# Overflow tiles in a free lane of every round, four of them on weights already on chip

**Trace summary.** The page is one execution under the profiler, slowest core; times in us unless marked ns, Lnnn a source line. Parts: engine busy times, 40 slices in busy tenths (PEclk is TensorE's granted clock), DMA queues, the critical chain, the costliest instruction groups (busy, mean ns, idle before and its releaser), DMA issues.

```text
span 147.9 us, 2768 instructions
## 1 busy us (share of the span) xinstructions
PE 125.2 (85%) x1015; PEld 79.4 (54%) x1015; DVE 69.4 (47%) x252; ACT 59.1 (40%) x180; POOL 31.0 (21%) x62
## 2 busy tenths in 40 slices
PE   4999689999699896998979987899969943799980
PEld 4986446679554395643968866363522520125630
DVE  0569864553749648487478367880402000011003
ACT  4256956223559517497085740150130030000331
POOL 5005897000000000000000004387577200000000
PEclk9999999999999999999999999999999997589999
DMA  3999999999999991000007400079999999996000
GB/s 98 321 361 415 419 417 421 417 421 423 426 419 421 419 410 71 0 0 0 0 0 186 100 0 0 4 279 368 419 414 426 425 414 421 420 424 250 9 0 35
DMA packets 8284, 38.72 MB, mean 262 GB/s; under 512 B 968, under 2 KB 3280, under 8 KB 4432
## 3 DMA queue, kind: packets, MB, share of 16 engines
q1 hardware_dynamic: 5680, 22.30, 39.1%
q0 software_dynamic: 2304, 15.73, 26.1%
q10 hardware_dynamic: 288, 0.54, 1.0%
HBM read 38.43 MB, written 0.13 MB: 261 GB/s over the span
## 4 chain that ended last, share of the span: by engine, by line
PE 49%; ACT 15%; DMA 13%; DVE 12%; issue 4%; POOL 4%; POOLq 1%; DVEq 0%; ACTq 0%
DMA w1w<-in_w,w_row 13%; ACT attn L558 10%; PE scores_ps L887 7%; PE gates_ps L914 5%; PE gates_ps L679 4%; PE scores_ps L705 4%; PE gates_ps L672 4%; PE bank L721 4%; POOL w1w L486 3%; PE gates_ps L741 3%; PE bank L642 3%; PE scores_ps L647 2%; PE bank L741 2%; PE bank L679 2%; ACT rh_nn L574 2%
## 5 line engine op out<-in xcount | busy, mean ns | idle before, releaser
L558 ACT ACTIVATE attn<-scores_ps,neg_max,r_ctx 128x64 f32<-128x64 f32 x48 | 18.7, 422 | 5.9 <-DVE neg_max L1037 5.9
L887 PE MATMUL scores_ps<-w1w,aw 128*32 128x512 f32 x88 | 15.4, 641 | 5.8 <-DMA w1w<-in_w,w_row 5.4
L1270 DVE TENSOR_TENSOR gw_area<-scores_ps,ctx_t 128x512 f32<-128x512 f32 x8 | 5.3, 688 | 26.3 <-PE scores_ps L887 26.3
L483 POOL TENSOR_TENSOR ctx_t<-euler,ctx_t 128x8 f32<-128x8 f32 x1 | 1.7, 1677 | 63.5 <-DVE ctx_t L1207 63.5
L914 PE MATMUL gates_ps<-w1w,attn 128*32 128x256 f32 x240 | 14.6, 381 | 0.0
L721 PE MATMUL bank<-ctx_area,attn 128*64 128x257 f32 x96 | 13.6, 396 | 0.8 <-DVE attn L1045 0.5
L705 PE MATMUL scores_ps<-ctx_t,aw 128*64 128x256 f32 x96 | 12.3, 388 | 1.4 <-ACT ctx_t L530 1.4
L887 PEld LDWEIGHTS scores_ps<-w1w,aw 128*32 128x32 f32 x88 | 3.2, 115 | 15.9 <-issue 10.7
L914 PEld LDWEIGHTS gates_ps<-w1w,attn 128*32 128x32 f32 x240 | 7.8, 110 | 6.0 <-issue 1.2
L558 ACT ACTIVATION_READ_ACCUMULATOR attn<-scores_ps,neg_max,r_ctx 128x1 f32 x48 | 10.7, 222 | 0.0
L456 POOL TENSOR_SCALAR ctx_area<-ctx_area,r_ctx 128x256 f32<-128x256 f32 x16 | 8.3, 540 | 9.8 <-PE gates_ps L665 9.8
(11 more groups left out here) (221 smaller groups left out, 225.4 us busy)
## 6 DMA issues: line engine op xcount, KB each, us to landing
w1w<-in_w SPq DMA_DIRECT2D x16, 1024.0 KB, 25.4
ctx_area<-in_ctx SPq DMA_DIRECT2D x4, 512.0 KB, 7.8
gw_area<-in_gru_w SPq DMA_DIRECT2D x2, 768.0 KB, 9.8
ctx_t<-in_b SPq DMA_DIRECT2D x8, 128.0 KB, 3.2
aw<-in_attn_w ACTq DMA_DIRECT2D x1, 512.0 KB, 4.4
rowv<-in_rows SPq DMA_DIRECT2D x1, 260.0 KB, 10.6
aw<-in_attn_w SPq DMA_DIRECT2D x1, 256.0 KB, 8.7
w1w<-in_w,w_row POOLq DMA_INDIRECT x10, 17.3
```

What stands on the lines that cost most here:

```text
L558: last = act.activation(attn[:, t, b, :], s_turned(g)[:, t - g * GT, b, :], ACT.Exp, bias=neg_max[:, t, b:b + 1], scale=r_ctx[:, t, b:b + ...
L887: last = pe.matmul(h_ps[n][l * CAP:(l + 1) * CAP, :], xg[:, c, o:o + CAP], w1_at[q, l][:, c * FF + n * 512:c * FF + (n + 1) * 512], start= ...
```

**Old kernel.**

| what | value |
|---|---|
| median of 3 runs | 148.74 us (148.22 to 148.99) |
| the profiled execution | 149.61 us |
| its span in the profile | 147.9 us |
| TensorE matmul busy | 125.2 us (85%) |
| GpSimd's transfer queue | 2304 packets, 15.73 MB, 26.1% of 16 engines' span |
| chain that ended last | PE 49%, ACT 15%, DMA 13%, DVE 12% |

**Computes.**

```python
w = jax.nn.softmax(xf @ Wg + bg, axis=-1)
top_w, top_idx = jax.lax.top_k(w, 2)
top_w = top_w / (top_w.sum(axis=-1, keepdims=True) + EPS_GATE)
cw = jnp.zeros((T, 8), xf.dtype).at[jnp.arange(T)[:, None], top_idx].add(top_w)
for e in range(8):                      # W1[e] 256x1024, W2[e] 1024x256
    h = jax.nn.gelu(xf @ W1[e] + b1[e], approximate=False)
    out = out + cw[:, e:e + 1] * (h @ W2[e] + b2[e])
# then a layer norm of out, with gamma and beta, added to x
```

**Change tried.** Every round now keeps lane 0 for an overflow tile, and lanes 1 to 3 for base tiles: rounds 0 and 1 hold the base tiles of experts 0 to 5, and lanes 1 and 2 of round 2 those of experts 6 and 7. The first four overflow tiles stand in lane 0 of the four rounds; TensorE loads the expert's number into a register and reads the weights in `w1w2` at that offset. The other three overflow tiles stand in lane 3 of round 2 and lanes 1 and 3 of round 3, and their six matrices are gathered; lane 2 of round 3 stays empty. The bias rows of lane 0 in rounds 0 and 1 are gathered too. The sums and the small transposes change their places in TensorE's order.

```diff
...
@@ -220,18 +222,17 @@
         ahead = sb("ahead", [P, P])
 
         W = C * FF
-        w1_at = {(q, l): w1w2[:, q * LANES + l, 0:W] for q in range(BASE_ROUNDS) for l in range(LANES)}
-        w2_at = {(q, l): w1w2[:, q * LANES + l, W:2 * W] for q in range(BASE_ROUNDS) for l in range(LANES)}
-        spill_w1 = [ctx_area[:, 0:W], ctx_area[:, W:2 * W], gw_area[:, 0:W], fold_area[:, 0:W]]
-        for j in range(SPILL):
-            at = (BASE_ROUNDS + j // LANES, j % LANES)
-            if j < LANES:
-                w1_at[at], w2_at[at] = spill_w1[j], w1w2[:, j, 0:W]
-            else:
-                w1_at[at], w2_at[at] = w1w2[:, j - LANES, W:2 * W], w1w2[:, j, 0:W]
+        ctx_0, ctx_1 = ctx_area[:, 0:W], ctx_area[:, W:2 * W]
+        gw_0, fold_0 = gw_area[:, 0:W], fold_area[:, 0:W]
+        home = {(e // 3, 1 + e % 3): e for e in range(E)}
+        fetched = {(2, 3): 0, (3, 1): 1, (3, 3): 2}
+        w1_at = {at: w1w2[:, e, 0:W] for at, e in home.items()}
+        w2_at = {at: w1w2[:, e, W:2 * W] for at, e in home.items()}
+        w1_at.update({(2, 3): ctx_0, (3, 1): gw_0, (3, 3): fold_0})
+        w2_at.update({(2, 3): ctx_1, (3, 1): gw_0, (3, 3): ctx_0})
 
         def lanes(q):
-            return [l for l in range(LANES) if (q, l) in w1_at]
+            return [l for l in range(1, LANES) if (q, l) in w1_at] + [0]
 
         aw_flat = aw[:, :, :, :].rearrange("p w c d -> p (w c d)")
         xg = aw_flat[:, 0:C * SLOTS].rearrange("p (c s) -> p c s", c=C)
...
@@ -413,10 +415,11 @@
                 sp.dma_start(w1w2[:, e, W:2 * W], w2[e * P:(e + 1) * P, :]).then_inc(expert_in[e], 16)
 
             sp.wait_ge(slots_back, 1)
-            for q in range(BASE_ROUNDS):
-                for l in range(LANES):
+            for q in range(2):
+                for l in range(1, LANES):
+                    e = home[q, l]
                     sp.dma_start(bias[q][l * CAP:(l + 1) * CAP, :],
-                                 b1[q * LANES + l:q * LANES + l + 1, :].to_broadcast([CAP, FF])).then_inc(bias_in[q], 16)
+                                 b1[e:e + 1, :].to_broadcast([CAP, FF])).then_inc(bias_in[q], 16)
 
             sp.wait_ge(fin_ready, 1)
             sp.dma_start(out[:, :], fin[:, :]).then_inc(out_done, 16)
...
@@ -485,22 +498,22 @@
             def gather(dst, table, row):
                 return pool.indirect_dma_start(dst, None, table[:, :], bass.IndirectOffsetOnAxis(ap=row, axis=0))
 
+            pool.wait_ge(rows_ready, 1)
+            for q in range(2):
+                gather(bias[q][0:CAP, :], b1, b1_row[0:CAP, q:q + 1]).then_inc(free_bias_in[q], 16)
             pool.wait_ge(rows_ready, 2)
-            for j in range(LANES):
-                gather(w1_at[BASE_ROUNDS, j], w1, w_row[:, j:j + 1]).then_inc(spill_w1_in[j], 16)
+            gather(w1_at[2, 3], w1, w_row[:, 0:1]).then_inc(spill_w1_in[0], 16)
             pool.wait_ge(h_ready, 2)
-            gather(bias[0][:, :], b1, b1_row[:, 0:1]).then_inc(bias_in[2], 16)
-            pool.wait_ge(up_done, 2)
-            for j in range(LANES):
-                gather(w2_at[BASE_ROUNDS, j], w2, w_row[:, j:j + 1]).then_inc(spill_w2_in[j], 16)
-            pool.wait_ge(y_raw, 1)
-            for j in range(LANES, SPILL):
-                gather(w1_at[BASE_ROUNDS + 1, j - LANES], w1, w_row[:, j:j + 1]).then_inc(spill_w1_in[j], 16)
+            gather(bias[0][:, :], b1, b1_row[:, 2:3]).then_inc(bias_in[2], 16)
+            gather(w2_at[2, 3], w2, w_row[:, 0:1]).then_inc(spill_w2_in[0], 16)
+            gather(w1_at[3, 1], w1, w_row[:, 1:2]).then_inc(spill_w1_in[1], 16)
+            gather(w1_at[3, 3], w1, w_row[:, 2:3]).then_inc(spill_w1_in[2], 16)
             pool.wait_ge(h_ready, 4)
-            gather(bias[1][:, :], b1, b1_row[:, 1:2]).then_inc(bias_in[3], 16)
-            pool.wait_ge(up_done, 4)
-            for j in range(LANES, SPILL):
-                gather(w2_at[BASE_ROUNDS + 1, j - LANES], w2, w_row[:, j:j + 1]).then_inc(spill_w2_in[j], 16)
+            gather(bias[1][:, :], b1, b1_row[:, 3:4]).then_inc(bias_in[3], 16)
+            pool.wait_ge(up_done, 6)
+            gather(w2_at[3, 3], w2, w_row[:, 2:3]).then_inc(spill_w2_in[2], 16)
+            pool.wait_ge(up_done, 8)
+            gather(w2_at[3, 1], w2, w_row[:, 1:2]).then_inc(spill_w2_in[1], 16)
 
         CONSTS = 4
 
@@ -625,10 +638,12 @@
                 act.activation(xg[:, :, q * P:(q + 1) * P], xg_ps[q].rearrange("p (c s) -> p c s", c=C), ACT.Copy)\
                    .then_inc(xg_ready, 1)
             gelu(0)
+            copy_y(0)
+            gelu(1)
             act.wait_ge(gw_turned, 1)
             act.activation(g_turned, g_t_ps, ACT.Copy).then_inc(gw_t_ready, 1)
-            copy_y(0)
-            for q in range(1, ROUNDS):
+            copy_y(1)
+            for q in range(2, ROUNDS):
                 gelu(q)
                 copy_y(q)
             deviation(4)
@@ -872,6 +887,17 @@
                                      g_all[:, q * P:(q + 1) * P], start=(c == 0), stop=True, skip_group_check=True)
                 last.then_inc(xg_raw, 1)
 
+            free = {}
+
+            def load_free(q):
+                free[q] = pe.value_load(free_e[0:1, q:q + 1], min_val=0, max_val=E - 1)
+
+            def weights(q, l, second, columns):
+                if l == 0:
+                    o = W if second else 0
+                    return w1w2[:, bass.ds(free[q], 1), o + columns.start:o + columns.stop].rearrange("p e f -> p (e f)")
+                return (w2_at if second else w1_at)[q, l][:, columns]
+
             def up(q):
                 pe.wait_ge(xg_ready, q + 1)
                 for n in range(2):
@@ -879,13 +905,19 @@
                         pe.wait_ge(h_ready, 2 * (q - 1) + n + 1)
                     for c in range(C):
                         for l in lanes(q):
-                            if n == 0 and c == 0 and q < BASE_ROUNDS:
-                                pe.wait_ge(expert_in[q * LANES + l], 32)
-                            if n == 0 and c == 0 and q >= BASE_ROUNDS:
-                                pe.wait_ge(spill_w1_in[(q - BASE_ROUNDS) * LANES + l], 16)
+                            if q == 0 and n == 0 and c == 0:
+                                if l == 0:
+                                    for e in range(3, E):
+                                        pe.wait_ge(expert_in[e], 32)
+                                    pe.wait_ge(free_known, 1)
+                                    load_free(0)
+                                else:
+                                    pe.wait_ge(expert_in[home[q, l]], 32)
+                            if n == 0 and c == 0 and (q, l) in fetched:
+                                pe.wait_ge(spill_w1_in[fetched[q, l]], 16)
                             o = q * P + l * CAP
                             last = pe.matmul(h_ps[n][l * CAP:(l + 1) * CAP, :], xg[:, c, o:o + CAP],
-                                             w1_at[q, l][:, c * FF + n * 512:c * FF + (n + 1) * 512],
+                                             weights(q, l, False, slice(c * FF + n * 512, c * FF + (n + 1) * 512)),
                                              start=(c == 0), stop=(c == C - 1), skip_group_check=True)
                     last.then_inc(up_done, 1)
 
@@ -909,10 +941,10 @@
                     if f % 4 == 0:
                         pe.wait_ge(gelu_done, 2 * q + f // 4 + 1)
                     for l in lanes(q):
-                        if f == 0 and q >= BASE_ROUNDS:
-                            pe.wait_ge(spill_w2_in[(q - BASE_ROUNDS) * LANES + l], 16)
+                        if f == 0 and (q, l) in fetched:
+                            pe.wait_ge(spill_w2_in[fetched[q, l]], 16)
                         last = pe.matmul(y_ps[q % 2][l * CAP:(l + 1) * CAP, :], h_t[:, f * P + l * CAP:f * P + (l + 1) * CAP],
-                                         w2_at[q, l][:, f * D:(f + 1) * D], start=(f == 0), stop=(f == FC - 1),
+                                         weights(q, l, True, slice(f * D, (f + 1) * D)), start=(f == 0), stop=(f == FC - 1),
                                          skip_group_check=True)
                 last.then_inc(y_raw, 1)
 
...
@@ -932,9 +964,12 @@
             gather(0)
             up(0)
             for q in range(1, ROUNDS):
+                load_free(q)
                 gather(q)
             turn_h(0)
             up(1)
+            down(0)
+            turn_h(1)
             pe.wait_ge(cw_ready, 1)
             pe.transpose(cw_t_ps, cw[:, :], ident[:, :]).then_inc(cw_turned, 1)
             pe.wait_ge(gw_ready, 1)
@@ -942,22 +977,20 @@
             for q in range(ROUNDS):
                 last = pe.transpose(g_t_ps[:, q * P:(q + 1) * P], g_weighted[:, q * P:(q + 1) * P], ident[:, :])
             last.then_inc(gw_turned, 1)
-            down(0)
-            turn_h(1)
             up(2)
             pe.wait_ge(cw_t_ready, 1)
+            down(1)
+            turn_h(2)
             pe.wait_ge(b2_in, 16)
```

(72 more changed lines are left out.)

**Estimate beforehand.** Transfers were taken to bound the mixture of experts. The gain was bounded at 10.8 us; about 4 us for bias, last matrix, register loads and addressing came off, leaving 7 and a forecast of 141.5 us, range 137.5 to 145.5.

**After the run.** New time over old: 0.9356, so faster.

The changed kernel takes 139.29 us (median, 138.46 to 139.6) against 148.87 us for the kernel before on the same chip: 9.58 us less, a ratio of 0.9356 with a 95% interval of 0.9299 to 0.9413. Medians count every execution, and some of the old kernel's were slower than the rest, while the ratios and their intervals compare fast executions alone. The prediction was 141.5 us, with a range of 137.5 to 145.5.

A forecast was written before the change was run, and what follows sets the result against it.

The forecast's parts named there:

- The transfers as the bound, and TensorE after them: In the mixture of experts, a 19.17 us transfer wait precedes the fourth round; with fewer gathers, TensorE's own work should remain.
- TensorE's own work: From the first up product to the last sum: 39.8 us of TensorE work, bounding the gain at 10.8 us.
- The late bias: At the first bias addition: the free lane's gathered bias comes late, costing an estimated 1 to 2 us.
- Loads of the register: In TensorE's queue: four register loads, without a measured price, were allowed 1 us.
- Register addressing: In TensorE's queue: 48 matmuls with a register's offset, without a measured price, were allowed 2 us.
- The danger that each would hold the queue for 0.25 us: In TensorE's in-order queue: 48 such matmuls add 12 us, giving about 152 us with other losses; slower had chance 0.08.
- The last gathered matrix: Issued after the fourth up product: 6.7 us of transfer against 5.4 us of other TensorE work, 1 us of wait.
- The order of sums and transposes: In TensorE's order of sums and small transposes: the prediction gave this move no price.

**Why the prediction was right in its direction and range, and where its sum was off.**

**The cause.** The kernel got faster because the weights of the overflow tiles no longer queue. Before, fourteen gathered matrices of 1 MB kept the transfer engines full (a DMA share of 1.0, 419 to 425 GB/s) until the weights of the fourth up product were in, and TensorE waited for them. With the same fourteen gathers in the same order, but 256 bytes a row in place of 8 KB (so that the overflow tiles get wrong weights), the old kernel took 137.41 us against 149.46 us: the bytes are worth 12 us, and neither the number of gathers nor their issue on GpSimd holds the kernel. About 0.7 us of the 12, an estimate, is TensorE's clock, whose mean was 0.84 in the product after the wait and 1.00 without a wait. The changed kernel gathers six matrices and gains 9.58 us (ratio 0.9356, interval 0.9299 to 0.9413).

**The transfers as the bound, and TensorE after them: right.** The prediction read from the chain of waits that 19.17 us of one transfer stood ahead of the fourth round and that TensorE's own work would set the end without it. In the changed kernel TensorE's stretch from the first up product to the last sum fell from 50.60 to 40.07 us, with one wait for a transfer of 1.29 us left in it. One detail was misread: what stood behind that transfer was not the first product of the fourth round but the last 20 matmuls of it (129.18 us); four had run from 124.29 us on.

**TensorE's own work: too large.** The prediction added the durations of rows to 39.8 us, so that at most 10.8 us could be gained. With small gathers that stretch measured 38.33 us, a bound of 12.27 us. The rows of the timeline overlap: in the changed kernel a down product is listed with 3.64 us from 104.55 us, but the next transposes start at 108.11 us, 3.56 us later. The times between starts are what can be added.

**The late bias: not on the path.** The prediction took off 1 to 2 us because the gathered bias of the free lane would hold the first bias addition. VectorE did wait for it, 1.06 us:

```profile
98.59 1.29 DVE L1311 TENSOR_TENSOR gw_area<-scores_ps,ctx_t 128x512 f32<-128x512 f32 x2 [1.06 <-DMA ctx_t<-in_b,b_row]
```

But TensorE was still in its first up product during that wait. It gathered rows from 98.68 to 100.12 us, while the two additions ran (98.59 to 99.88 us), and went on to the transposes of h without a gap. The term was 0.

**Loads of the register: right in size.** Allowed was 1 us for four. With the four loads kept and a fixed address the first up product took 4.80 us, and 3.93 us without the loads: 0.87 us, all of it at the first load. The trace of the changed kernel lists them in TensorE's queue (ns, shortest, median and longest, then first and last start in us):

```profile
L893 PEldq TENSOR_LOAD <-free_e x4: 296/317/495, 94.2 to 97.1; - x4
```

The Trainium skill (DMA: Bandwidth & Descriptors, Latency and other measured facts) gives a `tensor_load` a floor of about 600 ns; the four loads measured here are shorter, 0.30 to 0.50 us, and the 0.87 us hold the register work behind the first load too. The other three loads began by 97.1 us, while TensorE still ran the first up product. The row gathers that they stand ahead of take 1.44 us from the first to the transposes of h behind them, as before (98.68 to 100.12 us, before 96.90 to 98.34).

**Register addressing: too large.** Allowed were 2 us for 48 matmuls. The stretch was 39.48 us with loads and fixed addresses and 40.07 us with the offsets, by single executions; about 0.2 us of the 0.59 us is a longer wait for the last gathered matrix. The rest, about 0.4 us, is not spread over the 48 matmuls: 0.12 us lies in the first up product, behind the load, and 0.25 us in the last down product, behind the wait for the matrix. The products between took as long with the offset as without. The danger that each would hold the queue for 0.25 us, and make the kernel slower, did not come about.

**The last gathered matrix: close, by two errors that cancel.** It was forecast to keep TensorE for 1 us, from 6.7 us of transfer against 5.4 us of other work; TensorE waited 1.29 us. But the transfer took 5.77 us; the two early gathers behind the 6.7 us were not alone (four were issued from 94.71 to 98.83 us). And TensorE had 4.6 us of other work left when it was issued (122.91 to 127.53 us).

**The order of sums and transposes: not priced, and worth little.** Alone in the old kernel it brought 0.6 us by the traces and 1.0 us by the whole times (ratio 0.9929, interval 0.9884 to 0.9974). Taken back in the changed kernel it cost nothing (138.88 us, ratio 0.9304, interval 0.9237 to 0.9371), because the last gathered matrix lands at its own time: TensorE waited 0.17 us for it in the old order and 1.29 us in the new.

**Together, and the luck in it.** The losses that the prediction lists, 1 to 2, 1, 1 and 2 us, add up to 5 or 6 us and not to the 4 us that it took off. By its own terms it should have said about 143 to 144 us, farther from the 139.29 us measured. In the changed kernel the stretch of 40.07 us is the 38.33 us of TensorE's work in the old order, less about 1.1 us that the new order saves, and 2.8 us of losses: 1.16 us in the first up product for the load and the waits ahead of lane 0, 0.4 us for the offsets and 1.29 us for the last matrix. The gain was 9.58 us where 7.2 were forecast.

**What to carry to other kernels.**

Where transfers keep all engines busy up to the wait, ask which of the bytes are already on the chip: a matmul can read them at an offset known only at run time for one register load of 0.9 us. For a floor, add the times between the starts of rows, not their durations. Before an engine's wait for a late input is charged to the time, look for what the engine that sets the end does in the same microseconds. Add up the listed losses themselves: here they were 5 to 6 us, and 4 were taken off.

**What was not expected of the hardware.**

An offset held in a register cost nothing that can be seen in the six products in the middle, and showed only in the first up product and, behind a wait, in the last down product: 0.27 us to the first matmul of its lane. The up products of the second round took 3.64 us with it and without. A lone gathered matrix of 1 MB took 5.4 to 5.8 us in the chains of four runs, and 32 KB took 2.5 us.

The start of the stretch varied from 92.18 to 94.33 us over the seven profiles, in a part that all these kernels share. TensorE's clock is one reason. From a product of the slot attention that TensorE began at 18.03 to 19.18 us, after a wait of 1.4 us in all seven, it was 74.14 to 74.16 us to the stretch in the three profiles with a clock of 1.00 in between. It was 75.80 us in three (the changed kernel, the small gathers and the new order alone), where the mean clock fell to between 0.60 and 0.65 from 18 to 21 us: the fall cost 1.65 us, and the same wait came with it in three profiles and without it in four. In the seventh, with the loads alone, the mean clock was 0.59 from 88 to 92 us, and it was 74.52 us. The rest is when that product began; why that varied was not tried. Whole times that differ by 1 us are therefore told apart here by their traces only.
